# First feed-forward layer: modulation folded into the input weights and the relu bias, two tiles to an output bank, and the input product issued ahead of the output product

## What was changed

The scale 1 + cb is multiplied into the input weights, once per batch, while the first attention runs. The shift sb goes through the input weights in one small product at the start of the stage, and with the input bias it becomes a relu bias for each batch. GpSimd no longer works in this stage, the tensor `h` is gone, and TensorE transposes the normalized tiles. The small extra bias product of each group is gone too. An output bank holds two tiles, four banks serve two groups, and one residual instruction handles two tiles. TensorE issues the input product of group s-1 ahead of the output product of group s-3. The loop over batches is unrolled on VectorE, ScalarE and TensorE.

```diff
+def unrolled(stages):
+    for s in range(B * GB + max(lag for lag, _ in stages)):
+        for lag, f in stages:
+            if 0 <= s - lag < B * GB:
+                f(*divmod(s - lag, GB))
...
# modulation, TensorE (gate rows, layer 0)
-                    for c in range(C):
-                        for k in range(C):
-                            ins = pe.matmul(core.ps[:, 4 + c, 0:B], w_sb[:, 0, k, GA * D + c * P:GA * D + (c + 1) * P],
-                                            s_sb[:, 0, k, :], start=(k == 0), stop=(k == C - 1))
+                    for i, row in enumerate((GA, CB, SB_)):
+                        for c in range(C):
+                            for k in range(C):
+                                ins = pe.matmul(core.ps[:, 4 + c, i * B:(i + 1) * B],
+                                                w_sb[:, 0, k, row * D + c * P:row * D + (c + 1) * P],
+                                                s_sb[:, 0, k, :], start=(k == 0), stop=(k == C - 1))
...
# modulation, VectorE
+                order(dve.tensor_scalar(core.scaleT[:, 0, c, :], core.ps[:, 4 + c, B:2 * B], 1.0, None, ALU.add))
+                order(dve.tensor_copy(core.scaleT[:, 1, c, :], core.ps[:, 4 + c, 2 * B:3 * B]))
...
# Feedforward0Weights.prepare, called in the first attention for each batch
-            if b == 0:
-                split3(order, core, self.bin_row[:, :], self.bin3[:, :], self.bin_hi[:, :], self.bin_rest[:, :])
+            for c in range(C):
+                order(dve.tensor_scalar(self.w_scaled[:, b, c, :], self.w_in[:, c, :], core.scaleT[:, 0, c, b:b + 1], None, ALU.mult))
...
# feedforward0, VectorE
+            dve.wait_ge(shifts_out, 1)
+            for b in range(B):
+                ins = dve.scalar_tensor_tensor(b1_all[:, b, :], w1[:, :], s_shift[:, b:b + 1], b1[:, :], ALU.mult, ALU.add)
+            ins.then_inc(biases, 1)
             finish_modulation(order, next_mod, sign)
...
             def residual(b, q):
-                for j in range(GT):
-                    g = b * TB + q * GT + j
-                    out_summed.ready(dve, g)
-                    x_ready.done(dve.tensor_tensor(core.x[:, g, :], ps[:, 4 + j, 0:D], core.x[:, g, :], ALU.add))
...
-            stream(order, GB, [(2, expanded), (3, residual)])
+                G = b * GB + q
+                for pair in range(PAIRS):
+                    out_summed.ready(dve, G * PAIRS + pair)
+                    x2 = core.x[:, G * GT + 2 * pair:G * GT + 2 * pair + 2, :].rearrange("p t n -> p (t n)")
+                    x_ready.done(dve.tensor_tensor(x2, ps[:, 4 + (q % 2) * PAIRS + pair, :], x2, ALU.add))
...
+            unrolled([(2, expanded), (3, residual)])
...
# feedforward0, GpSimd: the whole block goes
-                pool.tensor_tensor(h[:, p, :, :], norm[:, p, :, :], by_token(CB), ALU.mult).then_inc(multiplied, 1)
-                pool.wait_ge(multiplied, G + 1)
-                held()
-                h_ready.done(pool.tensor_tensor(h[:, p, :, :], h[:, p, :, :], by_token(SB_), ALU.add))
...
# feedforward0, ScalarE
-                                                   bias=b1[:, j:j + 1], scale=w1[:, j:j + 1]))
-
-            stream(Order(act, None), GB, [(1, turned), (0, normal), (2, expand)])
+                                                   bias=b1_all[:, b, j:j + 1],
+                                                   scale=w1[:, j:j + 1]))
+
+            act.wait_ge(shifts_in, 1)
+            act.activation(s_shift[:, :], ps[:, 3, 0:B], ACT.Identity, bias=weights.b_in[:, 0:1]).then_inc(shifts_out, 1)
+            act.wait_ge(biases, 1)
+            unrolled([(1, turned), (0, normal), (2, expand)])
...
# feedforward0, TensorE
-                        ins = pe.transpose(ps[:, c, j * P:(j + 1) * P], h[:, q % 2, j, c * P:(c + 1) * P], core.ident[:, :])
+                        ins = pe.transpose(ps[:, c, j * P:(j + 1) * P], norm[:, q % 2, j, c * P:(c + 1) * P], core.ident[:, :])
...
-                    pe.matmul(ps[:, 2 + q % 2, :], w_in[:, c, :], hT[:, q % 2, c, :], start=(c == 0), stop=False)
-                s_summed.done(pe.matmul(ps[:, 2 + q % 2, :], bin3[:, :], core.ones3[:, :], start=False, stop=True))
+                    ins = pe.matmul(ps[:, 2 + q % 2, :], w_scaled[:, b, c, :],
+                                    hT[:, q % 2, c, :], start=(c == 0), stop=(c == C - 1))
+                s_summed.done(ins)
...
-                for j in range(GT):
-                    x_ready.before(pe, G * GT + j, GT)
-                    pe.matmul(ps[:, 4 + j, 0:D], gT[:, q % 2, j * P:(j + 1) * P], w_gated[:, b, :], start=True, stop=False)
-                    out_summed.done(pe.matmul(ps[:, 4 + j, 0:D], core.ones3[:, 0:P], bo3[:, b, :], start=False, stop=True))
-
-            stream(Order(pe, None), GB, [(1, turn), (3, outs), (1, squeeze)])
+                for pair in range(PAIRS):
+                    bank = ps[:, 4 + (q % 2) * PAIRS + pair, :]
+                    x_ready.before(pe, G * PAIRS + pair, 2 * PAIRS)
+                    for j in range(2):
+                        to, tokens = bank[:, j * D:(j + 1) * D], (2 * pair + j) * P
+                        pe.matmul(to, gT[:, q % 2, tokens:tokens + P], w_gated[:, b, :], start=True, stop=False)
+                        ins = pe.matmul(to, core.ones3[:, 0:P], bo3[:, b, :], start=False, stop=True)
+                    out_summed.done(ins)
+
+            for c in range(C):
+                ins = pe.matmul(ps[:, 3, 0:B], w_in[:, c, :], core.scaleT[:, 1, c, :], start=(c == 0), stop=(c == C - 1))
+            ins.then_inc(shifts_in, 1)
+            unrolled([(1, turn), (1, squeeze), (3, outs)])
```

More of the change, by code:

```diff
@@ L168, in __init__ @@
         self.gateT = self.sb("gateT", [P, C, B])
+        self.scaleT = self.sb("scaleT", [P, 2, C, B])
         self.ident = self.sb("ident", [P, P])
@@ L417, in __init__ @@
         self.w_gated = sb("w_gated", [P, B, D])
-        self.bin_row, self.bin_hi, self.bin_rest = sb("bin_row", [3, P]), sb("bin_hi", [3, P], BF16), sb("bin_rest", [3, P])
-        self.bin3 = sb("bin3", [3, P], BF16)
+        self.w_scaled = sb("w_scaled", [P, B, C, P])
+        self.b_in = sb("b_in", [P, 1])
         self.bo_row, self.bo_gated = sb("bo_row", [3, D]), sb("bo_gated", [3, D])
@@ L433, in load @@
             sp.dma_start(self.w_out[rows, :], d["L0_ffn_Wout"]).then_inc(loaded, 16)
-            sp.dma_start(self.bin_row[:, rows], d["L0_ffn_bin_"].rearrange("(a n) -> a n", a=1).broadcast_to([3, M0])
-                         ).then_inc(loaded, 16)
+            sp.dma_start(self.b_in[rows, :], d["L0_ffn_bin_"].rearrange("(p a) -> p a", a=1)).then_inc(loaded, 16)
         sp.dma_start(self.bo_row[:, :], d["L0_ffn_bout"].rearrange("(a n) -> a n", a=1).broadcast_to([3, D])).then_inc(loaded, 16)
@@ L749, in feedforward0 @@
         tiles = lambda name: core.tiles("f0_" + name)
-        w_in, w1, b1, w2, b2, w_gated, bin3, bo3 = (weights.w_in, weights.w1, weights.b1, weights.w2, weights.b2,
-                                                    weights.w_gated, weights.bin3, weights.bo3)
+        w_in, w_scaled, w1, b1, w2, b2, w_gated, bo3 = (weights.w_in, weights.w_scaled, weights.w1, weights.b1, weights.w2,
+                                                        weights.b2, weights.w_gated, weights.bo3)
         norm = sb("norm", [P, 2, GT, D])
-        h = sb("h", [P, 2, GT, D])
+        s_shift = sb("s_shift", [P, B])
+        b1_all = sb("b1_all", [P, B, HALF])
         hT = sb("hT", [P, 2, C, GN])
@@ L757, in feedforward0 @@
         gT = sb("gT", [P, 2, GN])
[L759 to L762, removed]
+        var_ready, std_ready, o_sem, shifts_in, shifts_out, biases = (
+            sem(n) for n in ("var_ready", "std_ready", "order", "shifts_in", "shifts_out", "biases"))
+        x_norm, h_turned, hT_ready, s_summed, relu_ready, relu_used, out_summed, x_ready = (
+            tiles(n) for n in ("x_norm", "h_turned", "hT_ready", "s_summed", "relu_ready", "relu_used", "out_summed",
+                               "x_ready"))
         ps = core.ps
+        PAIRS = GT // 2
         block = ctx.enter_context(nc.Block())
@@ L774, in expanded @@
                 G = b * GB + q
-                out_summed.before(dve, (G - 1) * GT + 1, 2)
+                out_summed.before(dve, (G - 1) * PAIRS + 1, 2)
                 for j in range(HALF):
@@ L785, in residual @@
             def residual(b, q):
-                for j in range(GT):
-                    g = b * TB + q * GT + j
-                    out_summed.ready(dve, g)
-                    x_ready.done(dve.tensor_tensor(core.x[:, g, :], ps[:, 4 + j, 0:D], core.x[:, g, :], ALU.add))
-                x_ready.ready(dve, b * TB + q * GT + GT - 1)
-                tile_stats(order, core, [b * TB + q * GT + j for j in range(GT)])
-            stream(order, GB, [(2, expanded), (3, residual)])
-            finish_stats(order, core, var_ready, std_ready)
[L796 to L805, removed]
-                held()
```

(17 more changed lines are left out.)

## What the kernel has to compute

```python
mod = (_silu(L0_c) @ L0_wmod).reshape(4, 6, 1, -1)
sa, ca, ga, sb, cb, gb = (mod[:, i] for i in range(6))
...
h = _layernorm(x) * (1 + cb) + sb                 # per token, 256 features
s = einsum('btd,dm->btm', h, Win) + bin_          # 256 -> 64
r = relu(s[..., None] * W1 + b1)                  # 64 -> 64 x 16
g = einsum('btmh,mh->btm', r, W2) + b2            # -> 64
x = x + gb * (einsum('btm,md->btd', g, Wout) + bout)
```

## The kernel as it stood

| | |
|---|---|
| time, median of 3 (range) | 4295.14 us (4291.28 to 4301.51) |
| profiled execution: time, and its span | 4296.93 us, 4295.1 us |
| span in the first feed-forward | 452.7 to 692.2 us, about 239 us |
| granted TensorE clock, whole span / 500 to 525 us / 575 to 600 us | 0.944 / 0.66 / 0.70 |
| from 575 to 600 us: busy PE, DVE, ACT, POOL | 15.5, 20.7, 16.7, 9.7 us of 25 |
| sums over W2 on VectorE (L782): mean, median, longest of 112 | 981, 751, 2925 ns |
| modulation on GpSimd (L807 and L810), 16 of each | 39.1 and 39.5 us busy |
| ScalarE for one group: relu, normalize, copy out of PSUM | 5.44, 2.06, 1.02 us |

### Profiler output for the unedited kernel

The page is one execution under the profiler, slowest core; times in us unless marked ns, Lnnn a source line. Parts: engine busy times, 40 slices in busy tenths (PEclk is TensorE's granted clock), DMA queues, the critical chain, the costliest instruction groups (busy, mean ns, idle before and its releaser), DMA issues. The chain is left out here.

```text
span 4295.1 us, 71705 instructions
## 1 busy us (share of the span) xinstructions
PE 3940.8 (92%) x25404; PEld 1567.3 (36%) x25404; DVE 3775.7 (88%) x6476; ACT 2852.4 (66%) x5526; POOL 539.5 (13%) x627
## 2 busy tenths in 40 slices
PE   7777566979999999999999999999999999499999
PEld 4544233622222223322222322222322222256666
DVE  6666785679999999999999899999899994599997
ACT  3444465718888887788888688888688888144443
POOL 1222332400000000000000000000000000233332
PEclk9888667969999999999999999999999999699999
DMA  3000002531222222112222121222122221000000
GB/s 119 0 1 0 0 0 67 186 110 36 54 59 58 52 63 53 48 52 62 56 52 64 43 56 52 62 53 58 43 62 53 57 58 31 23 14 17 17 17 18
DMA packets 268539, 206.94 MB, mean 48 GB/s; under 512 B 177195, under 2 KB 229169, under 8 KB 267188
## 3 DMA queue, kind: packets, MB, share of 16 engines
q1 hardware_dynamic: 268212, 202.71, 17.0%
HBM read 142.32 MB, written 59.24 MB: 47 GB/s over the span
## 5 line engine op out<-in xcount | busy, mean ns | idle before, releaser
L1254 DVE TENSOR_REDUCE a_pieces<-ps 128x1 f32<-128x512 f32 x4096 | 2542.2, 683 | 56.3 <-PE ps L1363 48.0
L1341 ACT ACTIVATE a_prob<-ps 128x512 f32<-128x512 f32 x4096 | 2117.4, 603 | 469.6 <-PE ps L1395 469.6
L1363 PE MATMUL ps<-a_ka,a_qa 48*128 48x512 bf16 x4096 | 1343.4, 386 | 22.3 <-DMA a_ka<-qk_parts 21.3
L1389 PE MATMUL ps<-a_qa,a_ka 48*128 48x512 bf16 x4096 | 1169.9, 380 | 14.0 <-ACT a_prob L1341 14.0
L1395 PE MATMUL ps<-a_qb,a_kb 50*128 50x512 bf16 x4096 | 1162.5, 377 | 3.6 <-DMA a_qb<-a_topT 3.6
L1412 PE MATMUL ps<-a_prob,a_vh 128*32 128x512 f32 x8192 | 1092.7, 605 | 0.7 <-ACT a_prob L1341 0.7
L1389 PEld LDWEIGHTS ps<-a_qa,a_ka 48*128 48x128 bf16 x4096 | 291.1, 94 | 986.3 <-ACT a_prob L1341 848.4
L1363 PEld LDWEIGHTS ps<-a_ka,a_qa 48*128 48x128 bf16 x4096 | 310.0, 94 | 366.1 <-DVE a_pieces L1254 239.8
L1395 PEld LDWEIGHTS ps<-a_qb,a_kb 50*128 50x128 bf16 x4096 | 292.4, 95 | 240.5 <-issue 4.3
L1791 PE MATMUL ps<-f_w_gu,f_xT 128*128 128x512 f32 (+1 forms) x768 | 324.7, 559 | 1.9 <-ACT f_xT L1589 1.9
L1303 POOL CAST a_top_hi<-a_top 128x16 bf16<-128x16 f32 x64 | 12.7, 199 | 2319.5 <-DVE a_top L1257 2319.5
(11 more groups left out here) (212 smaller groups left out, 3612.6 us busy)
## 6 DMA issues: line engine op xcount, KB each, us to landing
qk_parts<-p_parts SPq DMA_DIRECT2D x64, 384.0 KB, 2.9
a_qb<-qk_parts SPq DMA_DIRECT2D x128, 192.0 KB
a_kb<-qk_parts SPq DMA_DIRECT2D x384, 64.0 KB
a_qa<-qk_parts SPq DMA_DIRECT2D x128, 128.0 KB
a_ka<-qk_parts SPq DMA_DIRECT2D x128, 128.0 KB
o_rows<-a_o_raw SPq DMA_DIRECT2D x64, 256.0 KB, 13.5
x<-in_L_attn_x SPq DMA_DIRECT2D x4, 2048.0 KB, 15.2
v_rows<-p_v SPq DMA_DIRECT2D x16, 512.0 KB, 3.8
```

What stands on the lines that cost most here:

```text
L1254: step_read.done(dve.tensor_reduce(pieces[:, n % 2, index // GB, index % GB:index % GB + 1], bank, AX_X, ALU.max))
L1341: units_out.done(act.activation(prob[:, g % 2, q, :], ps[:, u % S_BANKS, :], ACT.Exp, scale=0.25))
L1363: ins = pe.matmul(bank, qa[rows, r, t * P:(t + 1) * P], ka[rows, r, key:key + GN], start=True, stop=True)
L1389: pe.matmul(to, ka[rows, r, keys], qa[rows, r, tokens], start=True, stop=False)
```

## Measured

The edit saved 1.6% of the run time.

The kernel after takes 4226.08 us (median of four runs, 4221.59 to 4233.81), the kernel before 4293.21 us in the same comparison (4288.58 to 4301.51). The ratio is 0.9843 with a 95% interval of 0.9820 to 0.9866: 67 us faster. The forecast was 4235 us, in a range of 4220 to 4260.

A forecast was written before the change was run, and what follows sets the result against it. VectorE at 9.2 us per group was taken as the bound: 58 us saved in the groups and 8.5 in the filling, less 1 elsewhere, made 65 at best. Less 5 for TensorE, the forecast was 4235 us, range 4220 to 4260.

The forecast's parts named there:

- The bound: In the stage's groups: without GpSimd, VectorE bounds them at 9.2 us each, while ScalarE needs about 8.5.
- GpSimd's doing, twice over: In VectorE's groups, 12.7 against 9.2 us: GpSimd's passes stand between normalization and transpose, and lengthen sums (mean 981 ns, median 751).
- The filling: At the stage's start: loses two rounds of GpSimd work, gains shift product and biases; first sum about 8.5 us earlier.
- TensorE's charge: TensorE rounds of about 12 us at 1.2 GHz, 7.5 at 2.4: 5 us charged; 45 us if held at 1.2 GHz.
- The drain: At the stage's end, from 679.77 to the next stage's first normalization at 692.16: 12.4 us, which stays.
- The unrolled code as the way to a slower kernel: Fetching unrolled code, stalling every group by 5 us, would undo the gain: about 4315 us; slower given 0.02.
- The sum: Over the stage: groups 144.4 us instead of 202.8 save 58, filling 8.5, less 1 elsewhere: 65 at best, less TensorE's 5.
- the forecast's 1 us lost elsewhere: Outside the groups: the extra modulation matmuls and scaled weights cost about 1 us.

## Review

### Why the prediction was right, and where it was not

**Main cause.** GpSimd's modulation made VectorE's sums over the relu pieces longer, and VectorE bounds the stage. With GpSimd's two passes put back in front of the transposes and everything else as in the kernel after, the kernel took 4270.1 us instead of 4226.1, and the stage 43.6 us more. That is 36.6 us in the sums (990 ns in the mean instead of 751) and 8.9 us in the later start, less 1.9 us of waits. With passes of the same size run beside the stage, where nothing waits for them, the kernel took 4271.9 us and the sums were 40.7 us longer. So it is the work of GpSimd itself, not its place in the chain, that cost the groups their time. The kernel before has 41.0 us more sum time than the kernel after.

**Second cause.** The order of TensorE's products is worth about 16 us, by itself. With that one line put back, and GpSimd still gone, the kernel took 4241.8 us and the stage 16.5 us more. The output product then holds back the input product and the transposes of other groups while it waits for the sums, and VectorE's later waits for relu pieces rise from 1.9 to 23.2 - 5.3 = 17.9 us; in the kernel before they were 17.8. The two causes do not simply add up: 43.6 and 16.5 us, each taken with the other part new, are 60.1 of the stage's 70.5. Beside GpSimd's passes in the chain, the new order and banks shortened the stage by more, 239.5 - 212.5 = 27.0 us.

**The bound: right.** The prediction took VectorE's 9.2 us per group, read late in the stage where GpSimd was idle, as the pace of all sixteen groups. From the third group on they run at 9.07 us. The 0.13 us less is the shared banks': with these alone undone the groups took 9.2 us.

**GpSimd's doing, twice over: half right.** The prediction gave the whole difference between 12.7 and 9.2 us to GpSimd, once through longer sums and once through its place between normalization and transpose. The second half failed. A wait put there alone, with small copies in place of the long passes (4.9 us in most groups), lengthened the stage by 13.6 us, of which 9.6 were the later first sum; most groups stayed at 9.16 us. What the prediction booked as the chain's cost in the groups belonged to TensorE's order, which it gave no term: with the passes in the chain and the new order the waits were gone, and with the old order and no GpSimd they were back in full. Such a wait together with the old order was not run. That the total still came out is luck on this point, since the change happened to remove both; and as the kernel took 4241.8 us with the order put back, inside the range as well, the time alone could not have shown it.

**The filling: right, 1.3 us short.** The first sum was to come 8.5 us earlier; from the first normalization it comes 9.8 us earlier, 14.5 instead of 24.3 us.

**TensorE's charge: 3 us too large.** The prediction charged 5 us for rounds of TensorE's work of about 12 us at 1.2 GHz. Such rounds still occur (the input product takes 3.78 us at 544.40 and 1.98 at 553.93), but VectorE's groups waited for relu pieces only twice after the first, 1.64 and 0.35 us. That the buffered relu pieces carry it over a slow round is likely, but no run took them away. The granted clock was 0.84 from 484.9 to 603 us, and 0.75 over the same stretch in the kernel with the old order, where TensorE stood idle for over 4 us in some groups.

**The drain: right.** From the residual that follows the last sums to the next stage it takes 621.62 - 609.36 = 12.26 us, against 12.4 before.

**The unrolled code as the way to a slower kernel: it did not happen.** The prediction asked what 5 us of stall in every group would cost. Nothing stalls the sums from 484.93 to the last one. The unrolled loops were not tested apart from the folding.

**The sum.** Forecast were 60 us, measured 67, and the sum has a slip of its own. From the first sum to the residual behind the last sums the forecast counted sixteen groups less one round of residual and statistics, 144.4 us, to which comes the charge of 5. Only 14 such rounds lie there, in both kernels, as the first group's residual comes after the second group's sums; at 9.2 us a group that is 141.6 us. Measured were 609.36 - 467.21 = 142.15 us. So 7.2 us of the difference lie here: 2.8 from the count, 3 from TensorE's charge, and 14 times 0.13 from the pace, less 0.4 in small gaps. The filling adds 1.3. The other way goes the forecast's 1 us lost elsewhere: the stage gives 70.5 us and the spans of the two profiled executions 67.1, so 3.4 are lost outside it, all of them behind the stage, as both reach it at 452.71. With one execution of each, and runs of one kernel 12 us apart, that loss has no shown cause. The misses partly cancel, and most of them lie on the side of caution.

### What to carry to other kernels

An engine that is busy for 13% of the span, and for 9.7 of 25 us in the stage, can still be the one to remove, if the bounding engine's instructions are longer beside it: compare the mean of a group of instructions with its median before blaming the chain of dependencies. On an engine that works its queue in order, an instruction that waits for the bounding engine belongs behind those that do not. When an explanation has two halves, look for a part of the change that could do one of them by itself; here one reordered line did it.

### What the runs showed of the hardware

VectorE and GpSimd held each other up, but not for every instruction. With GpSimd's passes in the chain, the sums that read two operands from SBUF and the first sum, a tensor_scalar from SBUF to SBUF, ran on until shortly after a pass had ended (0.53 to 1.76 us in one case, 0.29 us beyond the pass), while residuals with one operand in PSUM (two in 1.28 us) and statistics (four in 1.41 us) kept their times beside a pass of 2.69 us. The Trainium skill, page "SBUF — State Buffer", section "Who interferes with whom", says the same: "A DVE instruction with two SBUF inputs contends with a GpSimd instruction that reads SBUF", and one with at most one such input, outside the modes that use both ports, does not, while a tensor_scalar can enter such a mode; the trace agrees in which instructions grew longer, and does not show the mode itself.

It works in the other direction too. Twenty small copies of 128x16 on GpSimd took 2.81 us at 469.80, where VectorE was idle, 4.92 us beside VectorE's sums, and 8.18 us at 456.51 beside VectorE's longer instructions over 128x1024 (1.23 us each); single copies took 189 to 1187 ns.

GpSimd's passes cost slightly more where nobody waited for them (stage 217.3 us) than in the chain (212.5 us). Of the 4.8 us, 4.1 are longer sums (40.7 against 36.6) and 2.6 a wait later in the stage, less 1.9 of an earlier first sum (21.5 against 23.4). Why the passes met the sums more often there was not taken further.
